# The final stage of a small transformer kernel begun two half steps sooner, inside the last steps of its layers

### Which function is being tuned?

```python
for i in range(4):
    h = _ln(x, attn_ln_g[i], attn_ln_b[i])
    q, k, v = split(h @ Wqkv[i], 3)                    # 4 heads of 64
    a = softmax(einsum('bhqd,bhkd->bhqk', q, k) * 64 ** -0.5)
    x = x + einsum('bhqk,bhkd->bhqd', a, v) @ Wo[i] + bo[i]
    h = _ln(x, ff_ln_g[i], ff_ln_b[i])
    x = x + gelu(h @ W1[i] + b1[i]) @ W2[i] + b2[i]
h = _ln(x, ln_f_g, ln_f_b)
# final attention
q, k, v = lrelu(h @ Wq + bq), lrelu(h @ Wk + bk), lrelu(h @ Wv + bv)
scores = einsum('bqu,bku->bqk', q, k) / sqrt(128)
key_mask = sign(sum(abs(h), -1))
probs = softmax(where(key_mask == 0, NEG_FILL, scores))
out = einsum('bqk,bkf->bqf', probs, v) + h
h = _layernorm(h + gamma * normalized(out) + beta)
# routed MLP over the 7 tokens of the largest weights h @ wr + br
h = _layernorm(h + routed(gelu(h @ w1 + b1) @ w2 + b2, weights) + h)
```

### What does the change do?

The final norms of chunks 0, 1 and 2, and the first projections and queries and keys, move into items 31 and 32 of the layers' loop. The scores, masks, exponentials and projections of chunks 0 to 2 are put around the last burst, which itself stands behind those of chunk 0 and the projections of chunk 1. The final loop starts at step 4 (VectorE, ScalarE) and step 5 (TensorE). The first two products of probabilities and values are issued together in step 5, the second into PSUM columns of its own. The functions `magnitude`, `projected`, `values_out`, `final_exponential`, `final_norm`, `masked`, `final_sum`, `final_transposed`, `project`, `values`, `value_tokens`, `final_scores` and `probabilities_by_values` are defined earlier in the text, and are otherwise as before but for what is shown; `queries_keys` and `values_made` are the two halves of `projected`.

```diff
@@ -188,7 +188,9 @@
         ps_key = ps[:, 3, 4 * TOK:8 * TOK]
         ps_ft = ps[:, 2, 0:256]
         ps_val = ps[:, 2, 256:256 + CC]
-        ps_pv = ps[:, 4:8, 0:2 * TOK]
+
+        def ps_pv(c):
+            return ps[:, 4:8, 2 * TOK:4 * TOK] if c == 1 else ps[:, 4:8, 0:2 * TOK]
 
 
         WIDE = 2 * CC
...
@@ -420,6 +449,8 @@
                 v = (k - 3) // 2 if k % 2 and k >= 3 else None
                 if round_of(k, 8) is not None:
                     next_rstd(2 * round_of(k, 8) + 1)
+                if k == FINAL:
+                    queries_keys(0)
                 if round_of(k, 7) is not None:
                     g_out(k - 1)
                 if k < ITEMS:
@@ -439,29 +470,9 @@
                     next_rstd(2 * round_of(k, 6))
                 if round_of(k, 5) is not None:
                     burst(round_of(k, 5))
-
-            act.wait_ge(s["fin_in"], 16)
...
+                if k == FINAL - 1:
+                    act.wait_ge(s["fin_in"], 16)
+                    magnitude(0)
 
             def norm_square(g, place, ready, squared):
                 act.wait_ge(s[ready], g + 1)
@@ -473,18 +484,26 @@
                 act.wait_ge(s[ln], g + 1)
                 act.activation(wide(rstd, g), wide(lnv, g), ACT.Exp, scale=-0.5).then_inc(s[rs], 1)
 
+            values_made(0)
+            magnitude(1)
+            values_out(0)
             mlp_ln(PAIRS - 1)
             mlp_exp(PAIRS - 1)
-            magnitude(0)
-            projected(0)
+            final_exponential(0)
+            projected(1)
+            magnitude(2)
             burst(ROUNDS - 1)
-            for st in range(2, FINAL_STEPS):
-                if st - 1 < NCH:
+            final_exponential(1)
+            values_out(1)
+            projected(2)
+            magnitude(3)
+            for st in range(4, FINAL_STEPS):
+                if 4 < st <= NCH:
                     magnitude(st - 1)
                 if st - 2 < NCH:
                     values_out(st - 2)
                     final_exponential(st - 2)
-                if st == 3:
+                if st == 5:
                     next_rstd(PAIRS - 1)
                 if norm_pair(st, 5) is not None:
                     norm_square(norm_pair(st, 5), ps_oc, "oc", "osq")
@@ -496,7 +515,7 @@
                     norm_rstd(norm_pair(st, 8), ps_rv, eps5, "rvar", "rln", "rrs")
                 if st - 1 < NCH:
                     projected(st - 1)
-                if st == 2:
+                if st == 4:
                     next_rstd(PAIRS - 2)
 
             act.preload_act_table_set("gelu_apprx_tanh_and_others")
@@ -697,6 +716,8 @@
             def mlp_variance(k):
                 p, second = divmod(k, 2)
                 pe.wait_ge(s["fsq"], k + 1)
+                if k == ITEMS - 1:
+                    pe.wait_ge(s["dadd"], 1)
                 pe.wait_ge(s["sub"], min(k + 3, ITEMS))
                 if p and not second:
                     pe.wait_ge(s["fln"], p)
@@ -787,6 +808,85 @@
...
+            def project(c):
+                pe.wait_ge(s["dh"], c + 1)
+                if c:
+                    pe.wait_ge(s["qa"], 2 * c)
+                else:
+                    pe.wait_ge(s["u"], ITEMS)
+                    pe.wait_ge(s["tk"], ITEMS)
+                for w in range(2):
+                    for f in range(2):
+                        r = slice(64 * f, 64 * f + 64)
+                        mm = pe.matmul(ps_qk[:, f, w * CC:(w + 1) * CC], wqk[r, f, w, :], h[r, c * CC:(c + 1) * CC], start=True, stop=True)
+                mm.then_inc(s["qps"], 1)
...
+            def values(c):
+                if c == 0:
+                    pe.wait_ge(s["sub"], ITEMS)
+                    pe.wait_ge(s["ff"], NCH + PAIRS - 3)
+                if c:
+                    pe.wait_ge(s["vtk"], c)
+                pe.matmul(ps_val, wv, chunk(h, c), start=True, stop=True).then_inc(s["vps"], 1)
...
+            def final_scores(c):
+                pe.wait_ge(s["ka"], c + 1)
+                pe.wait_ge(s["qa"], 2 * (c + 1))
+                if c:
+                    pe.wait_ge(s["dadd"], c)
+                if c < 2:
+                    pe.wait_ge(s["fln"], PAIRS - 1 + c)
...
+            def probabilities_by_values(c):
+                st = c + 3
+                pe.wait_ge(s["dpt"], c + 1)
+                pe.wait_ge(s["vtk"], c + 1)
+                if c >= 2:
+                    pe.wait_ge(s["pvs"], c)
+                if c == 0:
+                    pe.wait_ge(s["att"], ITEMS)
+                    pe.wait_ge(s["ff"], NCH + PAIRS)
+                    pe.wait_ge(s["lnv"], NW + PAIRS)
...
@@ -817,87 +917,10 @@
...
+                if k == FINAL - 1:
+                    pe.wait_ge(s["fin_in"], 16)
+                    project(0)
+                    values(0)
 
             def centre_attended(g):
                 if g:
@@ -968,26 +991,35 @@
                                        start=(g == 0), stop=(g == 1))
                 mm.then_inc(s["fy"], 1)
 
-            mlp_variance(ITEMS - 1)
-            project(0)
-            values(0)
-            hidden(PAIRS - 2)
-            hidden(PAIRS - 1)
-
             final_scores(0)
             value_tokens(0)
+            hidden(PAIRS - 2)
+            mlp_variance(ITEMS - 1)
             project(1)
+            values(1)
+            hidden(PAIRS - 1)
+
+            final_scores(1)
+            value_tokens(1)
+            project(2)
+            values(2)
             mlp_out(PAIRS - 2)
             mlp_out(PAIRS - 1)
-            values(1)
             next_variance(PAIRS - 2)
 
-            for st in range(3, FINAL_STEPS):
+            final_scores(2)
+            value_tokens(2)
+            project(3)
+            values(3)
+            next_variance(PAIRS - 1)
+
+            for st in range(5, FINAL_STEPS):
                 if st - 2 < NCH:
                     final_scores(st - 2)
                     value_tokens(st - 2)
-                if st == 3:
-                    next_variance(PAIRS - 1)
+                if st == 5:
+                    probabilities_by_values(0)
+                    probabilities_by_values(1)
                 if st == FINAL_STEPS - 1:
                     final_hidden(0)
                     final_hidden(1)
@@ -1182,6 +1214,42 @@
...
+            def attended(c):
...
+                dve.wait_ge(s["pv"], max(c + 1, 2))
...
@@ -1195,8 +1263,14 @@
                     mlp_normalised(2 * round_of(k, 4))
                 if round_of(k, 6) is not None:
                     stream_mlp(2 * round_of(k, 6))
+                if k == FINAL - 1:
+                    final_norm(0)
                 if k < ITEMS:
                     softmax_sum(k)
+                if k == FINAL - 1:
+                    final_norm(1)
+                if k == FINAL:
+                    final_norm(2)
                 if round_of(k, 5) is not None:
                     mlp_normalised(2 * round_of(k, 5) + 1)
                 if round_of(k, 8) is not None and 2 * round_of(k, 8) + 1 + NW < PAIRS:
@@ -1267,15 +1305,20 @@
                 dve.wait_ge(s["fw2_c"], 2)
                 dve.tensor_tensor(fw2, fw2, fw2_r[:, :, None].to_broadcast([128, 2, DIM]), ALU.subtract).then_inc(s["fw2_c"], 1)
 
-            final_norm(0)
+            masked(0)
             mlp_normalised(PAIRS - 1)
-            final_norm(1)
+            final_sum(0)
+            final_norm(3)
+            final_transposed(0)
             dve.tensor_scalar(wrb[:, :], ones_bd, col[:, WR:WR + 1], float(DIM), ALU.mult, ALU.mult).then_inc(s["wrb"], 1)
             centred_fw2()
-            for st in range(2, FINAL_STEPS):
-                if st == 3:
-                    stream_mlp(PAIRS - 1)
-                if 0 <= st - 4 < NCH:
+            masked(1)
+            final_sum(1)
+            stream_mlp(PAIRS - 2)
+            stream_mlp(PAIRS - 1)
+            final_transposed(1)
+            for st in range(4, FINAL_STEPS):
+                if 6 <= st < NCH + 4:
                     attended(st - 4)
                 if norm_pair(st, 9) is not None and st - 2 >= NCH:
                     weight_out(norm_pair(st, 9))
@@ -1283,8 +1326,9 @@
                     masked(st - 2)
                 if st < NCH:
                     final_norm(st)
-                if st == 2:
-                    stream_mlp(PAIRS - 2)
+                if st == 5:
+                    attended(0)
+                    attended(1)
                 if st - 2 < NCH:
                     final_sum(st - 2)
                 if norm_pair(st, 9) is not None and st - 2 < NCH:
@@ -1368,10 +1412,10 @@
             pool.affine_select(out=tri[:, :, :], in_=tri[:, :, :], compare_op=ALU.is_gt, fill=0.0, base=0,
                                pattern=[[1, TOK], [-1, TOK]], channel_multiplier=0).then_inc(s["tri"], 1)
             for c in range(NCH):
-                if c < 2:
-                    p = PAIRS - 2 + c
-                    pool.wait_ge(s["ff"], NCH + p + 1)
```

(102 more changed lines are left out.)

### What does the profiler show before the change?

The page is one execution under the profiler, slowest core; times in us unless marked ns, Lnnn a source line. Parts: engine busy times, 40 slices in busy tenths (PEclk is TensorE's granted clock), DMA queues, the critical chain, the costliest instruction groups (busy, mean ns, idle before and its releaser), DMA issues.

```text
span 344.6 us, 12123 instructions
## 1 busy us (share of the span) xinstructions
PE 289.9 (84%) x5288; PEld 212.3 (62%) x5288; DVE 208.3 (60%) x488; ACT 226.9 (66%) x431; POOL 71.3 (21%) x131
## 2 busy tenths in 40 slices
PE   3899999999568998988889888898887888865794
PEld 3899988998445665655556555564655655643451
DVE  3755976677555575747667475675845367632235
ACT  2538879989544467595766867667685586732485
POOL 3020000000024223314333233432314133220000
PEclk9999999999955899999999999999999699976698
DMA  7999999850000000000000000000000000000001
GB/s 301 430 427 430 431 425 359 292 239 2 0 0 4 2 2 4 4 2 2 5 2 4 2 2 4 3 2 3 4 2 2 2 2 4 3 2 2 1 2 65
DMA packets 3971, 29.90 MB, mean 87 GB/s; under 512 B 720, under 2 KB 1232, under 8 KB 1744
## 3 DMA queue, kind: packets, MB, share of 16 engines
q1 hardware_dynamic: 3920, 29.14, 20.8%
HBM read 28.57 MB, written 0.56 MB: 85 GB/s over the span
## 4 chain that ended last, share of the span: by engine, by line
PE 35%; DVE 25%; ACT 25%; POOL 6%; issue 5%; DMA 2%; SPq 0%; POOLq 0%; ACTq 0%
ACT sqp L305 6%; PE ps L550 4%; DVE pt L1157 3%; PE ps L688 3%; POOL pn L1357 3%; ACT arena L409 3%; ACT L414 3%; DMA hp<-in_pk 2%; PE ps L760 2%; DVE hp L1140 2%; DVE sqp L1042 2%; PE ps L703 2%; ACT arena L404 2%; DVE x L1168 2%; DVE arena L1177 2%
## 5 line engine op out<-in xcount | busy, mean ns | idle before, releaser
L305 ACT ACTIVATE sqp<-arena 128x3072 f32<-128x3072 f32 x16 | 44.2, 2760 | 14.4 <-DMA arena<-in_x 14.3
L550 PE MATMUL ps<-arena,wp 128*64 128x128 f32 x768 | 47.4, 281 | 1.6 <-DMA arena<-in_x 1.6
L550 PEld LDWEIGHTS ps<-arena,wp 128*64 128x64 f32 x768 | 43.3, 141 | 3.0 <-DVE wp L1033 1.5
L718 PE MATMUL ps<-arena,vo_all 128*128 128x136 f32 x256 | 39.3, 299 | 4.4 <-ACT arena L398 4.1
L718 PEld LDWEIGHTS ps<-arena,vo_all 128*128 128x128 f32 x256 | 33.3, 197 | 11.8 <-ACT arena L398 11.8
L1042 DVE TENSOR_TENSOR sqp<-sqp 128x1536 f32<-128x1536 f32 x16 | 28.1, 1756 | 15.4 <-ACT sqp L305 15.2
L404 ACT ACTIVATE arena<-arena 128x272 f32<-128x272 f32 x32 | 13.7, 429 | 34.2 <-DVE arena L1177 34.1
L1157 DVE STREAM_TRANSPOSE pt<-pn 128x512 f32<-128x512 f32 x32 | 22.6, 707 | 14.9 <-POOL pn L1357 14.9
L688 PE MATMUL ps<-hp,mu_all 64*64 64x136 f32 x256 | 28.8, 314 | 2.4 <-POOL hs L1335 2.4
L1357 POOL TENSOR_TENSOR pn<-arena,ri 128x272 f32<-128x272 f32 x32 | 21.2, 662 | 43.4 <-DVE ri L1152 43.4
L691 PE MATMUL ps<-hs,mu_all 64*64 64x136 f32 x256 | 28.7, 315 | 0.0
(11 more groups left out here) (185 smaller groups left out, 608.6 us busy)
## 6 DMA issues: line engine op xcount, KB each, us to landing
arena<-in_x SPq DMA_DIRECT2D x16, 1536.0 KB, 10.6
pt<-in_pk SPq DMA_DIRECT2D x1, 1280.0 KB, 15.0
pk<-in_pk SPq DMA_DIRECT2D x1, 642.0 KB, 7.5
pk<-in_pk SPq DMA_DIRECT2D x1, 606.0 KB, 7.9
out<-arena SPq DMA_DIRECT2D x4, 136.0 KB, 1.7
hp<-in_pk SPq DMA_DIRECT2D x1, 408.0 KB, 3.2
hp<-in_pk SPq DMA_DIRECT2D x1, 384.0 KB, 8.4
wimg<-x SPq DMA_DIRECT2D x2, 4.2 KB, 1.9
```

The lines of the kernel that those rows point to most:

```text
L305: act.activation(sqp[:, q % 2, :], xin[:, q % RING, :, :].rearrange("p k n -> p (k n)"), ACT.Square).then_inc(s["squares"], 1)
L550: mm = pe.matmul(ps_patch(c)[64 * f:64 * f + 64, :], wp[:, HALF * h2 + j, :], xin[:, q % RING, j, f * PC:(f + 1) * PC], start=(h2 == 0 and ...
L718: mm = pe.matmul(ps_o, vo_all[:, l, hd * 128:hd * 128 + 128], G[:, c, :, :, :].rearrange("p (i h) a t -> p i h (a t)", h=HEADS)[:, :, hd, ...
```

### How fast was the old version?

| | |
|---|---|
| median of 3 runs | 347.01 us (346.58 to 356.13) |
| profiled execution, own time | 346.36 us |
| its span | 344.6 us |
| mean granted clock of TensorE | 0.933 |
| busy over the span: PE, DVE, ACT, POOL | 84%, 60%, 66%, 21% |

### What was predicted before the run?

No engine was taken as full; the end was set by when the last burst's output reaches the final steps of chunks 4 to 7. +3.1 us less about 0.5 gave 347.0 + 2.6 = 349.6 us, range 344.8 to 353.0.

### What happened to the run time?

| | before | after |
|---|---|---|
| median | 347.26 us (4 runs) | 353.27 us (4 runs) |
| lowest and highest | 346.58 to 356.13 us | 352.41 to 356.65 us |
| profiled execution, own time | 346.36 us | 352.41 us |
| its span | 344.6 us | 350.7 us |
| mean granted clock of TensorE | 0.933 | 0.925 |

The change made the kernel about 6.0 us slower by the medians. The execution of 356.13 us was a slow one and is left out of the ratio, which is that of the means of the others, 353.9 to 347.0 us. The changed kernel measured again took 353.21 us, against 346.49 us for the kernel before beside it: 6.7 us, a ratio of 1.0235 (1.0181 to 1.0288). That it is slower is clear; whether by more than 2% is not.

What follows compares the result with a forecast made beforehand.

Steps and rivals of the forecast that it cites:

- The slack of 4.5 us: Between pair 14's reciprocal root (280.19) and chunk 4's norm (284.72): some 4.5 us, which the new order uses up elsewhere.
- The burst would be 0.6 to 1.9 us later: Item 31's variance waits for chunk 0's scores and mask: burst 0.6 us later, 1.9 if TensorE's clock stays low.
- The MLP output products would move from 276.47 to about 279: On TensorE, behind values 2, which need ScalarE's copy of values 1 behind the burst: 2.5 us later.
- Chunk 4's norm near 286, its projection about 290.5: Pair 14's root at about 286 delays VectorE's norm (before 284.72), added products and step 5 norms, then the projection (before 287.38).
- 3.1 us: Forecast delay summed up to chunk 4's projection, kept to the end because both kernels then do the same work in order.
- the clock would give 0.5 back: Term taken off the +3.1 us sum: about 0.5 us for a TensorE clock that may fall less.

### Why was the prediction wrong?

The measured cause: the last burst's output reaches the norms and the first products of probabilities and values late, because its logarithms and roots stand behind the steps moved ahead of them on ScalarE; and the idle time that this and the table load leave on TensorE is followed by a granted clock of 1.2 GHz instead of 2.4. With the logarithms and roots of the last two MLP pairs (14 and 15) moved ahead on ScalarE the kernel took 349.89 us instead of 353.27. With TensorE's idle times filled by matmuls nobody reads as well, it took 346.73, the time of the kernel before. Measured against the kernel before beside each run (347.39 and 346.49 us), the loss of 6.0 us fell to 2.5 and then to 0.2: about 3.5 us came back with ScalarE's order and 2.3 more with the clock. Filling the wait alone gave 3.6, with the wait still there, so the two overlap in what they take.

The forecast was 349.6 us, between 344.8 and 353.0; the measured median was 353.27. Its steps:

- *The slack of 4.5 us between pair 14's root and chunk 4's norm would be used up, not turned into time.* Right. Chunk 4's norm started at 284.72 us in both profiles. Before, the root had been ready since 280.19; after, it ended at 284.69.
- *The burst would be 0.6 to 1.9 us later.* Wrong. From the table load of the burst before to that of the last one it was 19.44 us instead of 19.94 (the remaining 0.73 us by which the last load was sooner, 272.28 against 273.51, lie ahead of the change). Before, the clock was 0.67 over 266 to 271 us; with the projections and scores moved there it was 1.00, and the eight products of item 31's attention output took 1.19 us instead of 1.91.
- *The MLP output products would move from 276.47 to about 279, held by the values of chunk 2.* The wait was there, 3.03 us of it, but the products started at 277.22, as the burst was sooner. Moving them ahead of the values, with all else as changed, brought nothing: 353.18 us. This order was named as a main step; by itself it isn't the one that counts.
- *Chunk 4's norm near 286, its projection about 290.5.* Near for the projection (291.14 us), but by a partly other way, and so by luck. The forecast had the projection wait for VectorE's added products behind chunk 4's norm. What ended last was one link more: chunk 4's norm holds up the mask of chunk 3 on VectorE, the mask the exponential of chunk 3 on ScalarE, the exponential the logarithm of pair 15, and that logarithm the products of probabilities and values, for which TensorE idled 3.52 us. The norm itself was expected 1.3 us too late, and this link made up for it.
- *From chunk 4's projection on both kernels would do the same work in the same order, so that 3.1 us would stay 3.1, and the clock would give 0.5 back.* This step failed, and its miss is what carried the time past the range. The work is the same, but it took longer: from chunk 4's projection to the end it was 59.56 us instead of 57.22, so 2.34 were lost where 0.5 was to be gained. Of these 1.23 us lie up to chunk 7's projection (12.58 us instead of 11.35), with a clock of 0.50 from 288 to 296 us where it had been 1.00. The other 1.11 lie behind it, where the clock was 0.50 to 0.51 from 308 to 320 us; before, it was 0.56 to 0.86 over these 12 us. With 14 matmuls nobody reads put into the 3.52 us of idle time, and the wait no shorter, this piece fell to 55.84 us. The clock was counted for the stretch where the change adds work, and not for the stretch where it adds idle time; its term was put at -0.5 us, and filling idle time took off 2.3 us with the roots moved ahead and 3.6 without.

The sum of the profiles closes: 1.23 us gained up to the table load, 4.99 lost from there to chunk 4's projection, 2.34 lost behind it, 6.10 in all, against spans of 344.6 and 350.7 us.

What stays open: how much of the 4.99 is clock within that piece. A second profile of the changed kernel, with a granted clock of 0.50 and 0.64 from 280 to 288 us instead of 0.90 and 0.95, had 6.18 there. And the moved steps gained nothing even with both losses taken away (346.73 against 346.49 us): which wait then ends last wasn't followed. In that run the MLP output products still started 4.94 us behind the table load, against 2.96 before; putting them ahead of chunk 2's values together with the roots moved ahead was not run.

### What carries over to other kernels?

When steps of a next stage are moved ahead of the tail of the last one, follow each result of that tail (here the roots from the last burst) through every in-order list it passes, and put the work that feeds it before the work that merely could be done early. Price each new idle time of TensorE twice: once as the wait, and once as the lower clock for the matmuls behind it; the profile's granted clock by stretches shows whether the second price is paid, and since it differs between executions of one kernel, the medians of several say what it costs. If the two can't be told apart in a trace, fill the idle time with matmuls that nobody reads: here that alone took 3.6 us off without removing the wait.

### What did the runs show of the hardware that was not expected?

- The changed kernel, profiled twice, was granted a clock of 0.90 and 0.95 from 280 to 288 us in one execution and 0.50 and 0.64 in the other; from the last burst's table load to chunk 4's projection it took 18.86 us in the one and 20.05 in the other.
- The 14 added matmuls, in an idle time of 3.5 us, kept the clock at 1.00 from 288 to 300 us, where it was 0.50 to 0.77 without them, and made the kernel 3.6 us faster (349.64 against 353.27 us).
